# A scratch clearing and a wait for it ahead of every second indirect call

## What was changed

A counter runs over all indirect calls in GpSimd's program order, gathers and scatters alike. Ahead of calls 0, 2, 4 and so on GpSimd clears a scratch of 128 x 256 float32 that nothing reads, and its queue waits until that clearing has signalled its end. All other waits, and the order of the calls, stay.

```diff
+BURST = 2
+        rest = sb("rest", [P, 256])
+        rested = sem("rested")
+            calls = itertools.count()
+
+            def rest_now():
+
+                n = next(calls)
+                if n % BURST == 0:
+                    nc.gpsimd.memset(rest[:, :], 0.0).then_inc(rested, 1)
+                    pool.wait_ge(rested, n // BURST + 1)
+
             def gather(f, b):
                         pool.wait_ge(xT_ready, before[0] * NGR + GROUP_OF[before[1]] + 1)
+                    rest_now()
                     pool.indirect_dma_start(xs[:, j % RING, :], None, xn_dram[KIND[f]][b], tile_rows(idx_in, b, j))\
                         .then_inc(ld_xs[j % RING], 16)
             def scatter(f, b):
                     pool.wait_ge(y_copied, p * NPAIR + j // 2 + 1)
+                    rest_now()
                     pool.indirect_dma_start(ys_dram[b], tile_rows(idx_out, b, j), ys[:, j % RING, :], None)\
                         .then_inc(st_ys[j // 2 % (RING // 2)], 16)
```

More of the change, by code:

```diff
@@ L2 @@
 from contextlib import ExitStack
+import itertools
 import numpy as np
```

## What the kernel has to compute

```python
# x: [2, 1024, 128]
x = x + 0.5 * L0_ffn(layernorm(x))    # 8 experts, hidden 344, silu(g) * u, top 2
x = x + L0_attn(layernorm(x))         # recurrence over the sequence
x = x + 0.5 * L0_ffn(layernorm(x))
x = x + 0.5 * L1_ffn(layernorm(x))    # 8 experts, hidden 512, top 2, biases
x = x + L1_attn(layernorm(x))         # retention, 16 heads
x = x + 0.5 * L1_ffn(layernorm(x))

def L0_ffn(x):                        # L1_ffn in the same manner
    topk_w, topk_idx = top_k(x @ Ws + bs, 2)
    combine = sum(one_hot(topk_idx) * softmax(topk_w)[..., None], axis=1)
    y = einsum('tef,efd->ted', silu(x @ Wg) * (x @ Wu), Wd)   # every expert
    return einsum('ted,te->td', y, combine)
```

## Where the time went without the edit

| | |
|---|---|
| median of three runs | 812.83 us (812.28 to 821.82) |
| the profiled execution, its span | 820.56 us, 818.7 us |
| granted TensorE clock, mean | 0.886 |
| TensorE busy | 633.4 us, 77% |
| VectorE busy | 387.9 us, 47% |
| ScalarE busy | 342.5 us, 42% |
| GpSimd busy | 387.3 us, 47%, 400 instructions |
| GpSimd idle ahead of scatters, waiting for `ys` | 194.2 us |
| GpSimd idle ahead of gathers, waiting for transposes | 59.2 us |
| ScalarE idle ahead of `gate`, `ys` and `hT`, released by "remote" | 46.1, 40.5 and 25.2 us |
| software DMA queue (the indirect calls) | 24.14 MB, 12.3% of 16 engines |

### Its profile

The page is one execution under the profiler, slowest core; times in us unless marked ns, Lnnn a source line. Parts: engine busy times, 40 slices in busy tenths (PEclk is TensorE's granted clock), DMA queues, the critical chain, the costliest instruction groups (busy, mean ns, idle before and its releaser), DMA issues.

```text
span 818.7 us, 12941 instructions
## 1 busy us (share of the span) xinstructions
PE 633.4 (77%) x4180; PEld 540.2 (66%) x4180; DVE 387.9 (47%) x1056; ACT 342.5 (42%) x667; POOL 387.3 (47%) x400
## 2 busy tenths in 40 slices
PE   2478977997489786887867875899967999966782
PEld 2377767787467785876766875766743558856772
DVE  6442115696549661514240304079688785410202
ACT  2334545654266343343445542632321324633451
POOL 1544755454544345536355354572212285456532
PEclk9998997999699898769889887999977999979887
DMA  9641122012301113112032013110030011212203
GB/s 339 198 145 34 36 71 56 27 33 62 81 27 29 23 56 91 36 49 45 28 97 65 28 36 84 38 37 8 20 87 8 21 37 33 59 39 85 61 27 113
DMA packets 45119, 50.19 MB, mean 61 GB/s; under 512 B 14456, under 2 KB 36344, under 8 KB 45056
## 3 DMA queue, kind: packets, MB, share of 16 engines
q0 software_dynamic: 11776, 24.14, 12.3%
q1 hardware_dynamic: 33280, 25.23, 9.7%
HBM read 32.04 MB, written 17.29 MB: 60 GB/s over the span
## 4 chain that ended last, share of the span: by engine, by line
PE 48%; another core or an unknown queue 10%; DVE 8%; issue 5%; ACT 4%; DMA 2%; POOL 1%; ACTq 1%; DVEq 0%; SPq 0%; POOLq 0%
PE bank L612 13%; PE bank L599 9%; PE bank L592 8%; PE pair L700 4%; PE pair L732 3%; PE bank L573 2%; PE pair L526 1%; DVE hT L1252 1%; PE pair L536 1%; ACT w_up L831 1%; DMA xs<-tokens_in,idx_in 1%; ACT hT L852 1%; PE pair L516 1%; PE bank L615 1%
## 5 line engine op out<-in xcount | busy, mean ns | idle before, releaser
L1086 POOL DMA_INDIRECT tokens_out<-ys,idx_out x184 | 189.5, 1030 | 241.4 <-ACT ys L899 194.2
L1076 POOL DMA_INDIRECT xs<-tokens_in,idx_in x184 | 188.1, 1022 | 167.3 <-PE bank L573 59.2
L612 PE MATMUL bank<-w,hT 128*128 x1288 | 191.8, 296 | 52.2 <-ACT hT L852 20.3
L612 PEld LDWEIGHTS bank<-w,hT 128*128 128x128 f32 x1288 | 175.3, 208 | 69.5 <-issue 68.6
L592 PE MATMUL bank<-xT_kept,w_up 128*128 128x128 f32 x1104 | 173.9, 307 | 47.1 <-ACT gate L849 13.2
L592 PEld LDWEIGHTS bank<-xT_kept,w_up 128*128 128x128 f32 x1104 | 157.9, 218 | 65.8 <-issue 34.7
L831 ACT ACTIVATE w_up<-w 128x728 f32 (+1 forms) x184 | 129.3, 718 | 47.1 <-DVE owner L1232 19.0
L1252 DVE TENSOR_TENSOR hT<-gate,bank 128x384 f32<-128x384 f32 x92 | 50.7, 552 | 177.0 <-PE bank L592 75.3
L599 PE MATMUL bank<-xT_kept,w_up 128*128 128x128 f32 x736 | 107.3, 296 | 17.7 <-ACT hT L852 8.1
L599 PEld LDWEIGHTS bank<-xT_kept,w_up 128*128 128x128 f32 x736 | 98.1, 207 | 26.4 <-issue 17.8
L852 ACT ACTIVATE hT<-bank 128x512 f32<-128x512 f32 x92 | 54.6, 595 | 109.9 <-PE bank L599 50.6
(11 more groups left out here) (169 smaller groups left out, 626.0 us busy)
## 6 DMA issues: line engine op xcount, KB each, us to landing
yg<-tokens_out SPq DMA_DIRECT2D x64, 128.0 KB
w<-in_w SPq DMA_DIRECT2D x8, 536.0 KB, 8.4
w<-in_w SPq DMA_DIRECT2D x8, 512.0 KB
xs<-tokens_in,idx_in POOLq DMA_INDIRECT x184
tokens_out<-ys,idx_out POOLq DMA_INDIRECT x184
tokens_in<-xn SPq DMA_DIRECT2D x8, 256.0 KB
tokens_in<-xn SPq DMA_DIRECT2D x8, 254.0 KB
out<-x SPq DMA_DIRECT2D x8, 128.0 KB
```

The source lines that it names most:

```text
L612: last = mm(y, hT[0:n_f, n % 2, c * P:(c + 1) * P], w_of(k, e, WD[k] + c * P, P, n_f), start=(c == 0), stop=(k == 0 and c == CH[k] - 1))
L1076: pool.indirect_dma_start(xs[:, j % RING, :], None, xn_dram[KIND[f]][b], tile_rows(idx_in, b, j))\
L1086: pool.indirect_dma_start(ys_dram[b], tile_rows(idx_out, b, j), ys[:, j % RING, :], None)\
```

## A guess before measuring

The prediction saw TensorE with 48% of the chain, GpSimd 1%, and 82 us put down to an unknown queue. A third of that, 27 us, less 12 us of clearing cost left 15 us gained: 798 us, range 770 to 834 us.

## Timing with the edit

Change in run time: -2.8%.

With the clearings the kernel took 792.49 us (791.2 to 795.66, four runs), beside 815.0 us before (four runs): ratio 0.9717, 95% interval 0.9645 to 0.9789. It became faster by 22.5 us.

A forecast was written before the change was run, and what follows sets the result against it.

The forecast's parts named there:

- GpSimd has room: On GpSimd, busy 47% and 1% of the chain: most of the 83 us of clearings falls into its idle time.
- the price of a clearing: On GpSimd: 0.33 us each, 0.45 us a pair with the wait, 184 making 83 us; 12 us of it slows the kernel.
- the calls cause the stalls: ScalarE's stalls of 7.56 and 6.96 us, ending 2.0 and 2.4 us after call runs, come from uninterrupted GpSimd calls.
- what is held: At ScalarE's stalls: something it needs, its instructions perhaps, is held up by GpSimd's uninterrupted calls, with TensorE idle behind it.
- a pause lets it through: On GpSimd: a pause after each pair of calls, 0.7 us in place of 0.3 us, frees what ScalarE needs, shrinking stalls.
- the gain from it: In the chain's 82 us put down to an unknown queue: a third, 27 us, goes as the stalls shrink.
- The way to the other side: Clearings don't break the hold; runs and a dozen stalls lengthen: 12 us plus 11 us, 836 us; slower by over 2%: 0.23.

## Review

### Why the prediction was right on the time and wrong on the mechanism

**The main cause.** While GpSimd issues indirect calls one after the other, TensorE's semaphore signals arrive late, up to 8.5 us after the matmuls that raise them, and ScalarE, then TensorE itself, stand still until they come. The clearings stretch the spacing of the calls in a run (the mean time from start to start of calls less than 2 us apart) from 1.31 to 1.46 us; late time fell from 299 to 218 us in sum, TensorE's idle time from 185.3 to 167.5 us, and the kernel from 815.0 to 792.49 us. Within the trace before, none of 98 signals was late that had at most two indirect calls in the 8 us ahead of it, and 46 of 60 were that had six or seven. That it is the time put between calls close together, and not the clearing or the mere break, is shown by four kernels: one column cleared ahead of every call (spacing 1.40 us) gave a ratio of 0.999, 512 columns ahead of every second call (1.56 us) gave 0.912 and left no stall over 3.1 us, 256 columns ahead of every call (1.60 us) gave 0.939 with no late signal, and the same 184 clearings put eight in a row, which leaves the runs at 1.31 us, made the kernel slower by 1.8%. Mean spacing isn't the whole rule: 256 columns ahead of every second call, not waited for, had 0.984 at 1.41 us, and the eight in a row had late time of 231 us, nearly as little as the change. All these pauses were made by clearings; another filler was not tried.

**Right: GpSimd has room.** The prediction held that GpSimd, busy 47% and 1% of the chain, can take most of the clearings in its idle time. It took 60.4 us of them, and its share of the chain rose from 1% to 2%.

**Right in kind, too large: the price of a clearing.** Forecast were 0.33 us for 256 columns and 0.45 us a pair of calls with the wait, 83 us in all. The clearing took 0.328 us, but it starts the moment the call ends and the gap behind it is 0.27 us where it was 0.30 us without one: 0.30 us a pair, 184 x 0.30 = 55 us. How much of it lay on the path, forecast as 12 us, no run isolates: the kernel that has the clearings eight in a row lost 14.6 us, but its pauses of 3.2 us are not those of the change.

**Right: the calls cause the stalls.** The prediction saw that ScalarE went on 2.0 and 2.4 us after the last call of a run, and took that for a hold by the calls. When the calls were spaced out, the stalls went: 125.2 us of ScalarE's unexplained idle time before, 81.4 us with the change, 12.7 us with the wider clearing, none with one ahead of every call.

**Wrong: what is held.** The forecast guessed ScalarE's instructions. The semaphore events show TensorE's signals instead: a matmul ended at 496.60 us and its signal stands at 505.12 us. The semaphore that the stalled instruction waits for, and the time at which it was raised, would have told it.

**Wrong: a pause lets it through.** The step was "if a pause after each pair lets it through, the stalls shrink". As a break it does nothing measurable: with one column cleared ahead of every call, breaks of 0.40 us in place of 0.30 us, ScalarE's unexplained idle time was 117.5 us (125.2 before) and the ratio 0.999. What fits the runs is drainage: the calls leave something behind that clears if they come less densely. With the change 77 signals were still late (94 before), so pauses of 0.60 us ahead of every second call remove only part of it.

**Mis-sized: the gain from it.** The forecast took a third of the 82 us that the chain puts down to an unknown queue, 27 us, a guess; that share fell by 50 us. The profiled span became 25.0 us shorter, so half of the 50 us came back elsewhere in the chain, against 12 us forecast. The two errors partly cancel, which is luck: 15 us of gain were forecast, 22.5 us came, 798 us against 792.49 us. And the share is a loose measure: with one column ahead of every call it was 41 us, and the time didn't change.

**The way to the other side didn't occur.** It had the stalls last longer, as each run of calls becomes longer, to 836 us, which lies above the forecast's own range of 770 to 834 us. Each pair of calls did take 0.30 us longer, but fewer signals were late and by less in sum: how densely the calls come matters, and not only how long a run lasts.

**Open.** What the calls leave behind, and which path it shares with TensorE's signals. Late were signals that TensorE raises; those of ScalarE were not. By the Trainium skill (Perfetto Trace Analysis, DMA Instruction — SWDGE (GPSIMD)), the recorded end of such a call is when its last descriptor is written, and the DMA engines raise the semaphores later. That fits work which outlasts the call's 0.95 us, but no run here names the path. Nor was the spacing tried between 1.46 and 1.56 us, where most of the gain appears, nor beyond 1.60 us.

### What to carry to other kernels

If the profile names no instruction that ended a wait, find the semaphore of the stalled instruction and compare the time of its step with the end of the instruction that raises it: a late step is a different fault from late work. Here runs of indirect calls 1.31 us apart made TensorE's signals up to 8.5 us late; a clearing of 512 columns ahead of every second call, which spaced them 1.56 us apart on average on an engine that was busy 47%, brought 8.8%. Test a pause by its length and place, not only by its presence: of seven arrangements one lost 1.8%, two made no measurable difference, and four gained 1.6 to 8.8%.

### What the runs showed of the hardware that was not expected

- A semaphore step of TensorE can stand 8.52 us behind the recorded end of its matmul, while GpSimd issues indirect calls 1.31 us apart; steps of ScalarE's semaphores in the same trace were prompt, but for those at the very end.
- The effect is steep in the spacing: 1.40 us, nothing (0.999); 1.46 us, 0.972; 1.56 us, 0.912. But 1.41 us with fewer, longer pauses had 0.984, and 1.60 us had 0.939, where GpSimd set the pace.
- Between two GpSimd calls lie 0.30 us; a clearing of 128 x 1 took 0.115 us, of 128 x 256 0.328 us, of 128 x 512 0.542 us, and it starts at once behind a call, so with the wait it adds its own length less 0.01 to 0.03 us.
- The calls themselves became no quicker with more room (1.03 us on average before, 1.04 us after); TensorE's matmuls did, as its granted clock rose from 0.886 to 0.908 and, with 512 columns, to 0.933, and its busy time fell from 633.4 to 626.2 and 603.8 us: with 512 columns 29.6 of the 74.7 us by which the profiled span is shorter.
